# Reordered loads and copies in the setup of a three-layer compressed interaction network

### What is the reference?

```python
# x0 (512, 32, 64); W1 (64, 32, 32); W2, W3 (64, 64, 32); W_out (192, 1); all float32
def _cin_layer(W, b, xk, x0):
    return jnp.einsum('ohm,bhd,bmd->bod', W, xk, x0) + b[None, :, None]
h1 = _cin_layer(W1, b1, x0, x0)
h2 = _cin_layer(W2, b2, h1, x0)
h3 = _cin_layer(W3, b3, h2, x0)
pooled = jnp.concatenate([h1, h2, h3], axis=1).sum(axis=2)
return pooled @ W_out + b_out
```

### What does the change do?

Loads: on SyncE's queue W2 now stands ahead of granule 0's x, and granule 1's x stands behind the wait for granule 0's x and the first four x_rep copies. The constants come in parts: half the rows of rolls_f (VectorE zeroes the other rows of rolls), the MIX quarter of turns first, the two EXCESS quarters later, and ScalarE computes MIX_HALF from MIX. VectorE copies v ahead of the low part of x. On ScalarE the three splitting steps of granule 1 leave their place ahead of the bank copies: x_high stands ahead of bank 2, square_high ahead of bank 3, and square_full between w_hi and ac_high; cc_full now follows ac_high. On VectorE the first chunk's low part of CC follows the product AD. On GpSimd x_low of granule 1 waits for sym_done, and sq_low follows the low part of AD.

```diff
-    turns = np.concatenate([mix, mix / 2, *excess], 1)
+    turns = np.concatenate([mix, *excess], 1)
...
+            sp.dma_start(w2_sb, W2.rearrange("o h m -> o (h m)")).then_inc(w2_in, 16)
             load_x(0, x0_in)
-            sp.dma_start(w2_sb, W2.rearrange("o h m -> o (h m)")).then_inc(w2_in, 16)
+            sp.wait_ge(x0_in, 16)
+            rep(0, 0)
             load_x(1, x_in)
-            sp.wait_ge(x0_in, 16)
-            for g in range(QUADS):
+            stack_kinds(0, 0, 0)
+            rep(0, 1)
+            stack_kinds(0, 1, 0)
+            sp.dma_start(turns[:, EXCESS_C:, :].rearrange("p t c -> p (t c)"), turns_in[:, P:]).then_inc(excess_in, 16)
+            for g in (2, 3):
                 rep(0, g)
                 stack_kinds(0, g, 0)
...
             pool.wait_ge(x_lo_done, 1)
+
+            pool.wait_ge(sym_done, 6)
             x_low(1, 1)
-            pool.wait_ge(sq_lo_done, 1)
-            sq_low(1, 1)
             low_of(0, 0, AC)
             ad_high(0, 0, True)
             low_of(0, 0, AD)
+            pool.wait_ge(sq_lo_done, 1)
+            sq_low(1, 1)
...
-            act.dma_start(rolls_f[:], rolls_in).then_inc(rolls_in_sb, 16)
-            act.dma_start(turns[:].rearrange("p t c -> p (t c)"), turns_in).then_inc(consts_in, 16)
+            act.dma_start(rolls_f[0:UNITS, :], rolls_in[0:UNITS, :]).then_inc(rolls_in_sb, 16)
+            act.dma_start(turns[:, MIX, :], turns_in[:, 0:P]).then_inc(consts_in, 16)
...
-            nc.scalar.activation(rolls[:].rearrange("p t c -> p (t c)"), rolls_f[:], ACT.Copy).then_inc(rolls_ready, 1)
+            nc.scalar.activation(rolls[0:UNITS].rearrange("p t c -> p (t c)"), rolls_f[0:UNITS, :], ACT.Copy).then_inc(rolls_ready, 1)
+            act.wait_ge(consts_in, 16)
+            nc.scalar.activation(turns[:, MIX_HALF, :], turns[:, MIX, :], ACT.Copy, scale=0.5).then_inc(half_ready, 1)
             act.wait_ge(v_copied, 2)
...
-            x_high(1, 1)
-            square_high(1, 1)
-            square_full(1, 1)
-
             for bank in range(G_BANKS):
+                if bank >= 2:
+                    (x_high, square_high)[bank - 2](1, 1)
                 act.wait_ge(g_done, bank + 1)
...
-            act.wait_ge(ac_done, 1)
+            square_full(1, 1)
+            ac_high(0, 0, True)
             nc.scalar.activation(flat(sums[:, CC, :, :]), flat(sums[:, CC, :, :]), ACT.Square).then_inc(cc_full, 1)
-            ac_high(0, 0, True)
...
-            dve.wait_ge(x_hi_done, 1)
-            nc.vector.tensor_tensor(parts[:, 0, 1, :].bitcast(F32R), x_cols(0), parts[:, 0, 0, :], ALU.subtract).then_inc(x_lo_done, 1)
+
+            nc.vector.memset(rolls[UNITS:P].bitcast(F32), 0.0).then_inc(rolls_zero, 1)
             dve.wait_ge(v_done, 1)
             nc.vector.tensor_copy(v_w2[:, 0:FIELDS], acc[0:UNITS, 0, 0:FIELDS]).then_inc(v_copied, 1)
             nc.vector.tensor_copy(v_w2[:, FIELDS:WIDE], acc[0:UNITS, 0, 0:HALF]).then_inc(v_copied, 1)
+            dve.wait_ge(x_hi_done, 1)
+            nc.vector.tensor_tensor(parts[:, 0, 1, :].bitcast(F32R), x_cols(0), parts[:, 0, 0, :], ALU.subtract).then_inc(x_lo_done, 1)
...
-            square_low(0, 0, CC)
             dve.wait_ge(dd_hi, 1)
             product(0, 0, 0, 0, AD, True)
+            square_low(0, 0, CC)
...
             pe.wait_ge(rolls_ready, 1)
+            pe.wait_ge(rolls_zero, 1)
...
-            pe.wait_ge(consts_in, 16)
+            pe.wait_ge(half_ready, 1)
...
             def turn_late():
+                pe.wait_ge(excess_in, 16)
```

More of the change, by code:

```diff
@@ L136, in build @@
         wide_h, sym_done, low_done = sem("wide_h"), sem("sym_done"), sem("low_done")
-        linear_done = sem("linear_done")
+        linear_done, excess_in, half_ready, rolls_zero = sem("linear_done"), sem("excess_in"), sem("half_ready"), sem("rolls_zero")
         first_turned, rest_turned, sq_copied = sem("first_turned"), sem("rest_turned"), sem("sq_copied")
```

### What does the profiler show before the change?

How to read it: one execution, slowest core, us unless ns; L and a number is a source line. 1 busy time by engine, 2 the same in 40 slices (tenths; PEclk the granted TensorE clock), 3 DMA queues, 4 the chain that set the end, 5 groups by cost and what they waited for, 6 DMA issues and landing times.

```text
span 265.3 us, 3964 instructions
## 1 busy us (share of the span) xinstructions
PE 254.1 (96%) x1246; PEld 211.1 (80%) x1246; DVE 202.1 (76%) x211; ACT 216.2 (81%) x238; POOL 224.6 (85%) x125
## 2 busy tenths in 40 slices
PE   3879999999999999999999999999999999999996
PEld 3778677888888888888888888888888888888885
DVE  0034779868887889978887888799887888888892
ACT  2196678998889988998889988998899888887762
POOL 6342589899989999899989998999989998877880
PEclk9999999999999999999999999999999999999999
DMA  5978998887777857685769767685764576700000
GB/s 133 261 175 206 207 228 200 198 193 190 175 161 159 195 124 169 148 189 127 169 147 206 170 148 169 149 190 137 169 150 113 129 178 158 161 0 0 0 2 0
DMA packets 29951, 39.67 MB, mean 150 GB/s; under 512 B 21216, under 2 KB 21360, under 8 KB 29872
## 3 DMA queue, kind: packets, MB, share of 16 engines
q1 hardware_dynamic: 29184, 38.82, 64.0%
q10 hardware_dynamic: 528, 0.66, 0.9%
q0 software_dynamic: 224, 0.01, 0.1%
HBM read 5.91 MB, written 0.00 MB: 22 GB/s over the span
## 4 chain that ended last, share of the span: by engine, by line
PE 91%; DMA 4%; DVE 2%; ACT 2%; SPq 1%; issue 0%; DVEq 0%
PE acc L639 22%; PE acc L635 22%; PE acc L636 21%; PE sums L560 11%; PE acc L629 5%; PE acc L630 5%; DMA x_all<-x 4%; PE acc L580 3%; PE acc L590 1%; SPq L209 1%; DVE uv_sum L546 1%; DVE parts L475 0%; DVE sym L484 0%; ACT parts L323 0%; ACT z_hi L345 0%
## 5 line engine op out<-in xcount | busy, mean ns | idle before, releaser
L276 POOL TENSOR_TENSOR z_lo<-z,z_hi 128x1024 fp32r<-128x1024 f32 x64 | 154.0, 2411 | 23.1 <-ACT z_hi L345 20.5
L465 DVE TENSOR_TENSOR z_lo<-sums,z_hi 128x1024 fp32r<-128x1024 f32 x64 | 78.1, 1220 | 35.2 <-ACT sums L339 34.9
L635 PE MATMUL acc<-z_hi,w_hi 128*128 128x512 f32 x256 | 100.1, 391 | 0.3 <-DVE w_lo L505 0.2
L636 PE MATMUL acc<-z_hi,w_lo 128*128 128x512 f32 x256 | 99.6, 389 | 0.0
L338 ACT ACTIVATE z_hi<-sums 128x1024 fp32r<-128x1024 f32 x62 | 63.7, 1027 | 25.9 <-DVE z L460 25.9
L460 DVE TENSOR_TENSOR z<-sums,x_rep 128x1024 f32<-128x1024 f32 x64 | 77.9, 1217 | 1.8 <-PE sums L560 1.4
L639 PE MATMUL acc<-z_lo,w_hi 128*128 128x512 f32 x256 | 79.1, 389 | 0.0
L339 ACT ACTIVATE sums<-sums 128x1024 f32<-128x1024 f32 x62 | 63.4, 1022 | 0.0
L635 PEld LDWEIGHTS acc<-z_hi,w_hi 128*128 128x128 f32 x256 | 48.2, 188 | 11.1 <-DVE w_lo L505 0.6
L636 PEld LDWEIGHTS acc<-z_hi,w_lo 128*128 128x128 f32 x256 | 48.2, 188 | 9.9
L639 PEld LDWEIGHTS acc<-z_lo,w_hi 128*128 128x128 f32 x256 | 48.0, 188 | 9.9
(11 more groups left out here) (78 smaller groups left out, 123.0 us busy)
## 6 DMA issues: line engine op xcount, KB each, us to landing
x_rep<-x_all SPq DMA_DIRECT2D x128, 128.0 KB, 2.3
stack<-parts SPq DMA_DIRECT2D x128, 128.0 KB, 2.3
x_all<-x SPq DMA_DIRECT2D x8, 512.0 KB, 4.6
x_all<-W SPq DMA_DIRECT2D x2, 256.0 KB, 5.2
x_all<-W SPq DMA_DIRECT2D x1, 512.0 KB, 11.4
z<-W ACTq DMA_DIRECT2D x1, 256.0 KB, 6.4
turns<-turns_in ACTq DMA_DIRECT2D x1, 256.0 KB, 8.9
rolls_f<-rolls_in ACTq DMA_DIRECT2D x1, 128.0 KB, 6.1
```

Of the source, the lines that this page charges most:

```text
L276: nc.gpsimd.tensor_tensor(z_lo[:, s, t, :], z[:, s, t - AC, :], z_hi[:, s, t, :].bitcast(F32), ALU.subtract).then_inc(LO[t], 1)
L465: nc.vector.tensor_tensor(z_lo[:, s, t, :], flat(sums[:, t, :, :]), z_hi[:, s, t, :].bitcast(F32), ALU.subtract).then_inc(LO[t], 1)
L635: nc.tensor.matmul(out(h), w_hi[:, t, :], cut, start=start, stop=False)
L636: nc.tensor.matmul(out(h), w_lo[:, t, :], cut, start=False, stop=False)
```

### How long did it take before?

| what | value |
|---|---|
| median of 3 runs | 267.2 us (266.28 to 267.45) |
| the profiled execution, its own time | 267.14 us |
| its span in the profile | 265.3 us |
| PE busy | 254.1 us (96%) |
| ScalarE busy | 216.2 us (81%) |
| VectorE busy | 202.1 us (76%) |
| GpSimd busy | 224.6 us (85%) |
| PE on the chain that ended last | 91% |
| DMA on that chain | 4% |

### Faster or slower?

New time over old: 1.007, so slower.

The changed kernel took 268.16 us (median of 14 runs, 267.23 to 268.86), the kernel before, run beside it, 266.16 us (264.96 to 267.59): a ratio of 1.007, 95% interval 1.0053 to 1.0087, so slower by 0.7%; the medians lie 2.0 us apart. The first three runs of before, whose median was 267.2, lay in the upper half of the fourteen. The profiled execution after took 268.86 us over a span of 267.1 us, 0.7 us above its median; that of before, at 267.14 us, was 1.0 us above its own.

A forecast was written before the change was run, and what follows sets the result against it. The kernel was taken as bound by a serial setup chain, with TensorE hardly resting behind it. Terms -3.0 + 2.2 + 1.3 = +0.5 us gave 267.6 us, range 265.6 to 269.2.

The forecast's parts named there:

- an earlier start of the W2 matmuls: Setup on TensorE: W2 first and VectorE's copies of v released, start near 12.3 us instead of 15.21; -3.0 us.
- given back in the bank copies: Setup on ScalarE: bank 2 waits for granule 1's x, landing at 18.5 to 20 us; +2.2 us.
- a hole in the first chunk: TensorE waits for VectorE's low part of CC, ending near 31.7 us but wanted at 30.46, as cc_full ends later; +1.3 us.
- The setup term: Setup up to the last bank copy: near 22.2 us instead of 23.04, some 0.8 us of the 3 us left.

### Why was the prediction right on the order and short on the setup?

The prediction was 267.6 us, from -3.0 us for an earlier start of the W2 matmuls, +2.2 us given back in the bank copies and +1.3 us for a hole in the first chunk. The measured 268.16 us lies in its range of 265.6 to 269.2. But it put most weight on a change within 0.5%, and the kernel became slower by 0.7%: 2.0 us between the medians, where the sum was +0.5 us.

**The main cause.** Two reorderings made the kernel slower, and each is shown by a run. The larger is the load of granule 1's x: it is issued only behind granule 0's x and four x_rep copies, while ScalarE needs it ahead of bank 2. With this load alone put back the time fell from 268.16 to 266.75 us, 1.0017 of before (1.0 to 1.0034). The other is the order of the first chunk: cc_full, ScalarE's full square for the product CC, stands behind square_full and ac_high, and VectorE's low part of CC needs it. This order alone, put into the kernel before, took it from 266.28 to 267.46 us; in the changed kernel undoing it alone gave back only 0.6 us, as TensorE's slow pace stands right behind it (below). With both undone the kernel took 266.31 us, 0.9996 of before (0.9973 to 1.0018), so within this interval the two account for the whole loss, and the rest of the change brought nothing that can be measured.

**The hole in the first chunk** was forecast at 1.3 us, from the place of cc_full on ScalarE and the 1.23 us of VectorE's low part behind it. In the kernel with only that order TensorE waited 0.97 us for the low part of CC, and the time rose by 1.2 us. This step held.

**The setup term was mis-sized.** The forecast let the last bank be copied near 22.2 us, 0.8 us sooner than before; in the profile of the changed kernel it was copied at 23.44, 0.4 us later. The path was named rightly: ScalarE waited 1.29 us for granule 1's x, and the last two banks with a step ahead of each followed. The load came later than forecast. Granule 0's x was put at 11 to 12.5 us and landed at 13.44, so granule 1's x was issued at 16.02 us instead of near 15 and landed at 20.18, put at 18.5 to 20. Around that landing the DMA engines were nearly empty, since the next load waited for it (37 GB/s from 12 to 15 us; 194 before, 230 with granule 1's load put back). The W2 matmuls were late too, 13.04 us instead of 12.3, as the second part of W3 landed late and v was copied at 12.7; but they were not on this chain.

Part of the gap belongs to the single executions that were profiled. With the loads of the changed kernel, granule 0's x landed at 12.3 and 12.8 us in two other profiles; with the loads of before it landed at 11.1 us in another profile and not at 12.57, and the W2 matmuls began there at 13.74 us and not at 15.21. As the time behind the setup is the same in all profiles to 0.3 us, an estimate for the medians takes off what each profiled execution took above its median: 23.04 - 1.0 = 22.0 us for the last bank before, 23.44 - 0.7 = 22.7 us after. By this estimate the last bank came 0.7 us later, and with the hole of 1.2 us that makes 1.9 of the measured 2.0 us. The forecast of 22.2 us then missed the bank by 0.5 us; the larger miss, 1.0 us, is that the gain was counted from an execution that took 1.0 us more than the median.

**What the sum left out** is the 2.29 us in which TensorE waited for stack, issued behind granule 1's x, and TensorE's slow pace: the matmuls between 27.0 and 30.6 us went 0.43 us apart instead of 0.23. In the changed kernel this cost little, as TensorE still waited 0.18 us for the low part of CC. It mattered when the first chunk's order was put back: the wait vanished, but the rest matmuls of CC began only 0.3 us sooner behind the last bank, and the median fell by 0.6 us, not by the 1.2 us that this order costs in the kernel before.

**Where the earlier W2 matmuls went.** They ended at 20.34 us, 2.2 us sooner than in the profile of before, and 0.7 us sooner than in the other profile with the loads of before (21.04). With both costly parts undone they ended at 20.32 us, but the chain no longer runs through them: it goes from granule 0's x to ScalarE, and ScalarE is busy for 9.61 of 9.76 us from then on. First its chain, then the stretch:

```profile
2.94 9.87 DMA x_all<-x
...
12.84 1.06 ACT parts L330
...
21.07 0.49 ACT x_all L377
```

```profile
12.84:22.60 9.76, 9.45 (x69) 8.50 (x70) 3.42 (x5) 9.61 (x19) 0.52 (x2) 1.00 0.90 207
```

The fourth busy time is ScalarE's. It splits x of granule 0, copies the banks, and does two steps of granule 1 between them, so the last bank is copied 1.2 us behind its matmuls, where before it took 0.5 us. That costs 0.7 us of the gain. Another 0.9 us goes to TensorE's slow pace: the rest matmuls start 8.28 us behind the last bank, 7.42 before. Of 2.2 us in the profiles 0.6 us is left, and by the medians (266.31 and 266.16 us) nothing. That the two steps between the banks take the first part was read from the rows; a run without them between the banks was not made. Why the pace stays slow is open.

**The base.** The forecast started from 267.2 us, the median of three runs, to which its sum of +0.5 us would give 267.7; 14 runs gave 266.16. That 267.6 came within 0.6 us of 268.16 is in good part luck: the base was 1.0 us too high and the change about 1.5 us too small, and the two errors have opposite signs.

### What carries over to other kernels?

Letting an engine start sooner is worth only what the engine behind it can take: before counting such a gain, add up the in-order work of the next engine from its own last input on (here ScalarE, 9.6 us with hardly a pause). A load that is moved behind a wait on another load also lets the DMA engines run dry until that wait is over, so take its landing as the sum of wait, issues and transfer. Read such a chain, and the base from which a gain is counted, from more than one execution: a load of the setup landed 1.5 us apart in two profiles with the same loads.

### What did the runs show of the hardware?

After the setup TensorE's pace rose from 0.43 to 0.23 us for each 512 columns, which fits the two levels of 1.2 and 2.4 GHz, while the granted clock of the profile's rows read 1.00 at either pace. The first matmul at the full pace came 4.6 us behind the first roll in the kernel before, also with the new order of the first chunk alone, and 8.3 to 9.1 us behind it in the changed kernel and in it with the load, the order or both put back. The page "TensorE: Matmul & The Clock Gate" of the Trainium skill, section "Wait — 56ns, not 53.3ns?", gives 426.7 and 215.7 ns from start to start for 512 columns at the two levels. The traces agree with the first (0.43 us) and come near the second (0.23 us). In the four kernels with the late rise TensorE had an idle stretch of about 0.6 us between the turns, against 0.37 us in the two with the early one. Two kernels whose idle stretches between the turns were filled or closed do not decide whether that made the difference: in one, which also had the stretch ahead of the rolls filled, the full pace came 4.0 us behind the first roll, in the other 7.6 us.
